# The last batch's gates, weights and mixing in the idle pass-1 banks, ahead of the tail of the batch in front of it

## The chip, the cores and the metric

One core of one Trainium2 chip. The metric is device microseconds of one execution of the program; the kernel is run several times and the median counts. One further execution is profiled.

## The reference

Sixteen batches of 512 rows with 128 features go through a graph-attention layer and then through a block of four heads with four experts each (head width 32). The kernel has one phase for each. The change is in the second phase only, and of that in what follows the attention:

```
sx   = x @ hl_w.T + hl_b                       # per head n, D = 32
att  = softmax(q k.T * sqrt(D) + causal)       # per head n and expert e
out  = att @ v, zero where sx == 0             # (s, e, d) per head
gs   = softmax(out . gate_w + gate_b, over e)  # gates, four experts
mixed= sum over e of out[e] * gs[e]
hn   = layernorm(mixed + resid) * ln_g + ln_b
hx   = relu(hn fc1) fc2 (masked where hn == 0)
hx   = layernorm(hx + hn) * fn_g + fn_b
fout = hx * softmax(hx @ fgate_w.T, over heads)
x    = x + fout
```

## The kernel before

The second phase (`phase_ffn`) is written out by hand for five engines. Each engine runs the same three loops: over batches, over the four heads `n`, and over 11 units `u`; in each unit it does its share of pass 1 of the current head (`scores_pass1`, `reduce`: the row maxima of the scores, in the two banks of `b_p1`), its share of pass 2 of the head in front (`scores_pass2`, exponentials, values, sums), and then whatever `between(bt, n, u)` places there. An engine does its instructions in exactly this order; all dependences between engines are counted semaphores. Everything is unrolled, and no planner changes the order.

What follows the attention is spread over the two batches behind the current one. In the loop turn of batch `bt`, `t1 = bt - 1` is the batch whose heads have just ended and `t2 = bt - 2` the one before it. So in the turn 16, in which no new batch is begun, t1 is batch 15 (the last, `B - 1`) and t2 is batch 14; in the turn 17 only t2 = 15 is left.

The steps for t1 (line numbers of the profile, from the kernel before):

- `n == 2`, u 0: PE multiplies the head outputs OT (DVE, L1072) by the gate weights into `b_sum` (L1346). u 1: ACT copies `b_sum` to SG (L1165). u 6: PE turns SG into the bank `b_tail` (`turn`, L1227). That turn waits for `lg2` of t2, as t2's last step uses the same bank.
- u 7 to n 3, u 0: DVE's `weights_1` to `weights_4` (L970 to L1008) and ACT's exponential gexp (L1168) make the softmax over experts from it.
- n 2 u 10, n 3 u 2, 4, 6: PE turns the four tiles of OT into `b_tail`, one after the other (`natural`, L1381). n 3, u 1, 3, 5, 7: DVE multiplies each by its weights (`weigh`, L1016, into one of two halves of `wo`) and so frees the bank. n 3, u 2, 4, 6, 8: POOL sums over the experts and adds the residual (`mix`, three instructions, L874, L879, L881). u 9: DVE starts the first layer norm with a row sum over all four tiles (`mean`, L1024).

The steps for t2 in the same turns:

- n 0 and n 1: the rest of the first layer norm, fc1, fc2, and the start of the second layer norm, with `rstd_b` on POOL (`power`, L885) at n 1, u 9.
- n 2, u 1: DVE multiplies by rstd_b into `fo` (L1105). u 3: PE turns fo into `b_tail` (L1227), ACT makes foT of it (L1187), POOL applies scale and bias (`affine`, L890 and L892). u 5: PE multiplies foT by fgate (L1369), DVE's `gate_1` makes lg2 (L1045, L1047), ACT its exponential. u 6: `gate_2` makes fgw (L1053 to L1057). u 8: POOL multiplies fo by fgw to `res` (L928).
- n 3, u 6: DVE adds the residual x1 to res (L1126), and SP stores it (L845).

In the turn 17 all of the t2 steps run once more for batch 15, with nothing beside them.

Of the kernel before, what the change touches and what calls it, by code (L numbers as in the profile page):

```python
# [12 lines left out]
P = 128  # L13
B, N, F = 16, 512, 128
T = N // P
# [698 lines left out]
def phase_ffn(nc, t, k, sig, stack):  # L714
# [97 lines left out]

    FIRST, LAST = 0, B + 2

    with nc.Block() as block:
        @block.sync
        def _(sp):
# [49 lines left out]
        def _(pool):  # L867
# [33 lines left out]
            def body(bt):  # L901
                t1, t2 = bt.shift(-1), bt.shift(-2)
                for n in range(NH):
                    begun, ending = Head(bt, n - 1), Head(bt, n - 2)
                    for u in range(UNITS):
                        if ending.real() and u < ADDS:
                            if u == 0 and begun.real():
                                pool.wait_ge(S["minus_max"], begun.g + 1)
                            add(ending, T + u)
                        if n == 0 and t2.real():  # L910
                            if u == 3:
                                power(var_a, rstd_a, S["var_a"], S["rstd_a"], t2)
                            if u == 9:
                                pool.wait_ge(S["relu"], t2.num + 1)
                                pool.wait_ge(S["pmT"], t2.num + 1)
                                nc.gpsimd.tensor_tensor(h1[:], h1[:], pmT[:], ALU.mult).then_inc(S["h1"], 1)  # L916
                        if n == 1 and t2.real():
                            if u == 3:
                                pool.wait_ge(S["y2"], t2.num + 1)
                                nc.gpsimd.tensor_tensor(y2T[:], y2T[:], fxT[:], ALU.add).then_inc(S["y2T"], 1)  # L920
                            if u == 9:
                                power(var_b, rstd_b, S["var_b"], S["rstd_b"], t2)
                        if n == 2 and u == 3 and t2.real():
                            affine(fo, k["fn_g"], k["fn_b"], S["fo_chain"], S["fo"], t2)
                        if n == 2 and u == 8 and t2.real():
                            pool.wait_ge(S["fgw"], t2.num + 1)
                            pool.wait_ge(S["fo"], t2.num + 1)
                            nc.gpsimd.tensor_tensor(res[:], fo[:], bcast(fgw[:], 2, D), ALU.mult).then_inc(S["scaled"], 1)  # L928
                        if n == 3 and t1.real() and u in (2, 4, 6, 8):
                            mix(t1, u // 2 - 1)  # L930

            run_batches(body, FIRST, LAST)
# [2 lines left out]
        def _(dve):  # L935
# [29 lines left out]
            def weights_1(tb):  # L965

                ch = Chain(dve, S["w_chain"], 5, tb.num)
                sg = b_tail[:].rearrange("p (t q r) -> p t q r", t=T, q=4)
                dve.wait_ge(S["sgT"], tb.num + 1)
                ch.step(nc.vector.reciprocal(rsum[:], sg[:, :, :, 0:NH].rearrange("p t e n -> p t n e")))  # L970
                ch.settle()
                g = b_tail[:].rearrange("p (g r) -> p g r", r=D)[:, :, 4:4 + NE * NE].rearrange("p g (f e) -> p g f e", f=NE)
                nc.vector.tensor_tensor(gprod[:], g, bcast(rsum[:].rearrange("p t n e -> p (t n) e"), 3, NE),
                                        ALU.mult).then_inc(S["sgT_read"], 1)

# [35 lines left out]
            def weigh(tb, i):  # L1011

                dve.wait_ge(S["weight"], tb.num + 1)
                dve.wait_ge(S["on"], tb.num * T + i + 1)
                wait(dve, S["mixed"], tb.num * T + i - 1)
                nc.vector.tensor_tensor(wo[:, i % 2].rearrange("p n e d -> p (n e) d"),  # L1016
                                        b_tail[:].rearrange("p (g d) -> p g d", d=D),
                                        bcast(weight[:, i], 2, D), ALU.mult).then_inc(S["on_used"], 1)


# [40 lines left out]
            def between(bt, n, u):  # L1061
# [28 lines left out]
                if n == 1 and t2.real():  # L1090
                    if u == 2:
                        dve.wait_ge(S["fc2"], t2.num + 1)
                        nc.vector.scalar_tensor_tensor(out=y2T[:], in0=b_tail[:], scalar=k["b2"][:], in1=pmT[:],
                                                       op0=ALU.add, op1=ALU.mult).then_inc(S["y2"], 1)
                    y2_h = b_tail[:].rearrange("p (g d) -> p g d", d=D)
                    if u == 6:
                        mean(y2_h, sum_b, S["y2n"], t2.num + 1, S["ln_b"], t2)
                    if u == 7:
                        centre(y2_h, sum_b, yc2, S["ln_b"], S["yc_b"], t2)
                    if u == 9:  # L1100
                        variance(fo[:], var_b, S["sq_b"], S["var_b"], S["ln_b2"], t2)
                if n == 2 and t2.real():
                    if u == 1:
                        dve.wait_ge(S["rstd_b"], t2.num + 1)
                        nc.vector.tensor_tensor(fo[:], yc2, bcast(rstd_b[:], 2, D), ALU.mult).then_inc(S["yn_b"], 1)  # L1105
                    if u == 5:
                        gate_1(t2)
                    if u == 6:
                        gate_2(t2)
                if n == 2 and t1.real():  # L1110
                    if u == 7:
                        weights_1(t1)
                    if u == 8:
# [1 line left out]
                    if u == 10:  # L1115
                        weights_3(t1)
                if n == 3 and t1.real():
                    if u == 0:
                        weights_4(t1)
                    if u in (1, 3, 5, 7):  # L1120
                        weigh(t1, u // 2)
                    if u == 9:
                        mean(mixed_h, sum_a, S["mixed"], (t1.num + 1) * T, S["ln_a"], t1)
# [19 lines left out]
        def _(act):  # L1143
            def between(bt, n, u):
# [17 lines left out]
                if n == 2 and t1.real():  # L1162
                    if u == 1:
                        act.wait_ge(S["gate_mm"], t1.num + 1)
                        nc.scalar.activation(SG[:], b_sum[:], ACT.Copy).then_inc(S["SG"], 1)  # L1165
                    if u == 9:
                        act.wait_ge(S["w_chain"], (t1.num + 1) * 5)
                        nc.scalar.activation(gexp[:], logit[:], ACT.Exp).then_inc(S["gexp"], 1)  # L1168
                if n == 0 and t2.real():
# [54 lines left out]
        def _(pe):  # L1224
# [73 lines left out]
            def between(bt, n, u):  # L1298
# [63 lines left out]
                if n == 2 and t2.real():  # L1362
# [3 lines left out]
                    if u == 5:  # L1366
# [2 lines left out]
                            ins = nc.tensor.matmul(b_tail[:, NH * i:NH * i + NH], foT[:, P * i:P * i + P], k["fgate"][:],  # L1369
                                                   start=True, stop=True, skip_group_check=True)  # L1370
                        ins.then_inc(S["fg"], 1)
                if n == 2 and t1.real() and u == 6:
                    pe.wait_ge(S["SG"], t1.num + 1)
                    wait(pe, S["lg2"], t1.num)
                    turn(b_tail, lambda i: SG[:, P * i:P * i + P]).then_inc(S["sgT"], 1)

                def natural(i):

                    pe.wait_ge(S["sgT_read"], t1.num + 1) if i == 0 else pe.wait_ge(S["on_used"], t1.num * T + i)
                    for h in range(NH):  # L1380
                        ins = nc.tensor.transpose(b_tail[:, P * h:P * h + P], OT[:, t1.par, h, P * i:P * i + P], ident[:])  # L1381
                    ins.then_inc(S["on"], 1)

                if n == 2 and t1.real() and u == 10:
                    natural(0)
                if n == 3 and t1.real() and u in (2, 4, 6):
                    natural(u // 2)


# [54 lines left out]
```

## Time and profile before

| | us |
|---|---|
| median of 3 runs | 1246.3 |
| lowest and highest | 1241.85, 1251.68 |
| the profiled execution | 1242.66 |
| its span, first to last instruction | 1240.9 |
| busy: PE / DVE / ACT / POOL | 1071.9 / 967.9 / 793.6 / 692.1 |
| mean granted TensorE clock | 0.949 |

The span is what the trace covers; the profiled execution's own time is a little longer. All times in the rows are microseconds from the span's start.

### The profile page before, as it was taken

The page shows a single profiled execution, that of the slowest core. Times are in us where ns is not written, and L with a number is a line of the kernel's source. Part 1 is how long each engine was busy: PE and PEld are TensorE (multiplying, and loading weights), DVE is VectorE, ACT ScalarE, POOL GpSimd, SP SyncE. Part 2 cuts the span into 40 slices and gives each one's busy share as a digit, 9 for nine tenths or more (in the row PEclk, how much of TensorE's full clock was granted, in tenths as well). Part 3 has the DMA queues.
Part 4 walks back from the last instruction along what each step waited for, and adds up shares of the span by engine and source line. Part 5 has one row for each costly group of instructions (what it writes and reads, how often), then busy time and mean ns, then how long its engine had stood idle before and what let it go on. Part 6 is the DMA issues. An engine that isn't in the chain of part 4 may idle for free.

```text
span 1240.9 us, 21938 instructions
## 1 busy us (share of the span) xinstructions
PE 1071.9 (86%) x7335; PEld 586.4 (47%) x7335; DVE 967.9 (78%) x2573; ACT 793.6 (64%) x1504; POOL 692.1 (56%) x615
## 2 busy tenths in 40 slices
PE   5787888699899999899999999999999899999843
PEld 3554454354445545454544454545455445544421
DVE  5997996566878787888888888888888888798542
ACT  5786886167576667666666766676667676666610
POOL 4676774023546555555565655556465656555653
PEclk9998999599999999998999999999999999999965
DMA  6322340676464747474736364656565564743000
GB/s 194 120 93 87 127 111 1 99 99 90 60 94 62 106 64 101 66 97 61 96 62 95 62 96 76 90 81 89 80 88 81 77 95 62 108 68 51 11 9 8
DMA packets 74528, 99.72 MB, mean 80 GB/s; under 512 B 8240, under 2 KB 35280, under 8 KB 74416
## 3 DMA queue, kind: packets, MB, share of 16 engines
q1 hardware_dynamic: 74416, 98.32, 48.9%
q8 instruction: 59, 0.97, 0.4%
q14 instruction: 53, 0.43, 0.1%
HBM read 21.36 MB, written 4.19 MB: 21 GB/s over the span
## 4 chain that ended last, share of the span: by engine, by line
PE 59%; DVE 20%; ACT 7%; issue 6%; POOL 5%; DMA 2%; SPq 0%; POOLq 0%; ACTq 0%; DVEq 0%
PE b_out L1280 12%; PE b_p L1239 12%; PE b_p L1260 8%; PE b_sum L1293 7%; DVE b_p L947 4%; ACT s_prob_j L1216 4%; PE b_tail L1227 3%; PE b_tail L1381 3%; PE b_hp L613 3%; PE b_p L1244 2%; POOL rstd L310 2%; DVE s_row_max L952 2%; DVE e L368 2%; DVE fo L1105 2%; ACT b_p L1199 1%
## 5 line engine op out<-in xcount | busy, mean ns | idle before, releaser
L947 DVE CUSTOM_DVE_ANT_0 b_p<-b_p,causal 128x512 f32<-128x512 f32 (+1 forms) x512 | 316.3, 634 | 80.1 <-PE b_p L1239 78.3
L899 POOL TENSOR_TENSOR s_prob<-s_prob,s_prob_j 128x512 f32<-128x512 f32 x192 | 254.4, 1348 | 206.4 <-DVE minus_max L961 134.7
L1216 ACT ACTIVATE s_prob_j<-b_p 128x512 f32<-128x512 f32 x384 | 226.3, 589 | 116.3 <-PE b_p L1260 115.7
L1216 ACT ACTIVATE s_prob<-b_p 128x512 f32<-128x512 f32 x256 | 152.7, 597 | 152.8 <-PE b_p L1260 150.0
L1239 PE MATMUL b_p<-KS,QS_low 96*128 96x256 f32 (+3 forms) x512 | 175.0, 400 | 9.5 <-DVE s_row_max L947 4.2
L952 DVE TENSOR_REDUCE s_row_max<-b_p 128x2 f32<-128x512 f32 (+1 forms) x192 | 131.7, 686 | 46.6 <-PE b_p L1244 46.1
L1260 PE MATMUL b_p<-QS_high,KS 98*128 98x512 f32 x320 | 146.1, 457 | 19.0 <-ACT b_p L1199 17.4
L1199 ACT ACTIVATE b_p<-causalT 128x512 f32<-128x512 bf16 x255 | 153.3, 601 | 8.2
L1239 PE MATMUL b_p<-KS,QS_high 96*128 96x256 f32 (+3 forms) x512 | 156.9, 363 | 1.2
L1239 PEld LDWEIGHTS b_p<-KS,QS_low 96*128 96x128 f32 x512 | 91.2, 198 | 124.7 <-issue 41.2
L1260 PE MATMUL b_p<-QS_low,KS 98*128 98x512 f32 x320 | 142.4, 445 | 7.5 <-ACT b_p L1199 5.2
L1239 PEld LDWEIGHTS b_p<-KS,QS_high 96*128 96x128 f32 x512 | 88.3, 190 | 85.6 <-DVE s_row_max L947 42.3
L1280 PE MATMUL b_out<-s_prob_j,V 128*32 128x384 f32 (+2 forms) x1536 | 115.7, 406 | 1.5 <-ACT s_prob_j L1216 1.5
L885 POOL TENSOR_TENSOR rstd_b<-var_b,neg_half 128x16 f32<-128x16 f32 x16 | 46.6, 2912 | 110.8 <-DVE var_b L1036 110.8
L1280 PE MATMUL b_out<-s_prob,V 128*32 128x512 f32 x512 | 68.8, 609 | 19.4 <-DVE OT L1072 19.4
L1260 PEld LDWEIGHTS b_p<-QS_high,KS 98*128 98x128 f32 x320 | 62.3, 195 | 48.5 <-ACT b_p L1199 37.6
L310 POOL TENSOR_TENSOR rstd<-var_eps,neg_half 128x8 f32<-128x8 f32 (+1 forms) x20 | 42.7, 2133 | 71.0 <-DVE var_eps L359 71.0
L916 POOL TENSOR_TENSOR h<-h,pmT 128x512 f32<-128x512 f32 x16 | 18.6, 1163 | 101.0 <-ACT h L1179 101.0
L947 DVE DVE_READ_ACCUMULATOR2_ANT s_row_max<- 128x1 f32 x512 | 72.0, 141 | 0.0
L1260 PEld LDWEIGHTS b_p<-QS_low,KS 98*128 98x128 f32 x320 | 62.9, 196 | 17.7 <-ACT b_p L1199 11.5
L613 PE MATMUL b_hp<-probT,hs 128*128 128x512 f32 x128 | 66.9, 634 | 3.3 <-DVE probT L380 3.3
L1280 PEld LDWEIGHTS b_out<-s_prob_j,V 128*32 128x32 f32 x1536 | 37.3, 111 | 67.6 <-issue 50.6
(171 smaller groups left out, 2080.3 us busy)
## 6 DMA issues: line engine op xcount, KB each, us to landing
QS_low<-q SPq DMA_DIRECT2D x96, 256.0 KB, 5.6
QS_high<-q SPq DMA_DIRECT2D x96, 256.0 KB, 6.7
adj<-in_adj SPq DMA_DIRECT2D x16, 1024.0 KB, 5.6
KS<-s SPq DMA_DIRECT2D x48, 256.0 KB, 5.6
live<-live SPq DMA_DIRECT2D x64, 128.0 KB, 9.0
x_all<-in_x SPq DMA_DIRECT2D x16, 256.0 KB, 5.8
out<-fo SPq DMA_DIRECT2D x16, 256.0 KB, 5.7
QS_low<-mrow SPq DMA_DIRECT2D x32, 16.0 KB
```

Source lines behind the costliest of these rows:

```text
L310: nc.gpsimd.tensor_tensor(both(rstd, a, c), both(var_eps, a, c), k["neg_half"][:, 0:T * (a + c)].rearrange("p (k t) -> p k t", t=T), ALU.p ...
L613: return nc.tensor.matmul(b_hp[:], hs[:, g.par, m, 0:F], probT[:, m], start=(m == 0), stop=(m == T - 1))
L885: nc.gpsimd.tensor_tensor(out[:], var[:], k["neg_half"][:], ALU.pow).then_inc(out_sem, 1)
L899: nc.gpsimd.tensor_tensor(to, to, prob_j[:, v - T], ALU.add).then_inc(S["added"], 1)
L947: nc.vector.tensor_tensor_reduce(out=src, in0=src, in1=k["causal"][:, N - width:N], scale=1.0, scalar=-3e38, op0=ALU.add, op1=ALU.max, acc ...
L952: nc.vector.tensor_reduce(row_max[:, h.n % 2, es[0]:es[0] + len(es), tile], src, AX.X, ALU.max).then_inc(S["p1_reduced"], 1)
L1199: nc.scalar.activation(b_p2[:, w % 2].rearrange("p (e q) -> p e q", e=NE), bcast(k["causalT"][:], 1, NE), ACT.Copy).then_inc(S["seeded"], 1)
L1216: nc.scalar.activation(prob(h, v).rearrange("p e q -> p (e q)"), b_p2[:, v % 2], ACT.Exp, scale=SCALE).then_inc(S["p2_exp"], 1)
L1239: ins = nc.tensor.matmul(bank[:, i], QS[h.n // 2][0:KROWS, h.n % 2, e, P * tile:P * tile + P], KS[0:KROWS, h.bt.par, h.n, 0:width], start= ...
L1260: ins = nc.tensor.matmul(bank, KS[:, h.bt.par, h.n, P * j:P * j + P], QS[h.n // 2][:, h.n % 2, :, P * i:P * i + P], start=not seeded, stop ...
L1280: ins = nc.tensor.matmul(b_out[D * e:D * e + D, P * j:N].rearrange("p (i q) -> p i q", q=P), V[:, h.bt.par, j, D * h.n:D * h.n + D], prob_ ...
L1293: ins = nc.tensor.matmul(b_sum[D * e:D * e + D, P * j:N].rearrange("p (i q) -> p i q", q=P), k["ones_n"][:, h.n], prob_of(h, j, e), start= ...
```

## The change

For the last batch alone (`t1.num == B - 1`), in the turn 16:

- The gate turn, and the four turns of OT, go to the two banks of `b_p1` instead of `b_tail`, alternately (`tail_bank`): the gate turn and tiles 1 and 3 to bank 0, tiles 0 and 2 to bank 1. Pass 1 has no more work then. The gate turn waits for the last pass-1 reduction in place of lg2, and a tile's turn waits for the reader of the same bank two steps earlier.
- PE does the gate turn and tile 0 at n 2, u 2, tile 1 at u 4, tiles 2 and 3 at n 3, u 4 and 6. In the code of u 2 they stand ahead of t2's turn of fo (u 3).
- DVE does `weights_1` and `weights_2` at n 2, u 0 (ahead of t2's product fo at u 1), `weights_3` and `weights_4` at u 2, `weigh` of tiles 0 and 1 at u 3 and 4 (ahead of t2's `gate_1`), of tiles 2 and 3 at n 3, u 5 and 7 (t2's add of x1 stays at u 6).
- ACT does gexp at n 2, u 2 instead of 9.
- POOL mixes tiles 0 and 1 at n 2, u 6 and 7 (behind t2's affine at u 3, ahead of its res at u 8), tiles 2 and 3 at n 3, u 6 and 8.

All other batches keep their order and their bank.

```diff
--- before.py
+++ after.py
@@ -812,6 +812,10 @@
 
     FIRST, LAST = 0, B + 2
 
+    def tail_bank(tb, i):
+
+        return b_tail[:] if tb.num < B - 1 else b_p1[:, i % 2]
+
     with nc.Block() as block:
         @block.sync
         def _(sp):
@@ -922,11 +926,13 @@
                                 power(var_b, rstd_b, S["var_b"], S["rstd_b"], t2)
                         if n == 2 and u == 3 and t2.real():
                             affine(fo, k["fn_g"], k["fn_b"], S["fo_chain"], S["fo"], t2)
+                        if n == 2 and t1.num == B - 1 and u in (6, 7):
+                            mix(t1, u - 6)
                         if n == 2 and u == 8 and t2.real():
                             pool.wait_ge(S["fgw"], t2.num + 1)
                             pool.wait_ge(S["fo"], t2.num + 1)
                             nc.gpsimd.tensor_tensor(res[:], fo[:], bcast(fgw[:], 2, D), ALU.mult).then_inc(S["scaled"], 1)
-                        if n == 3 and t1.real() and u in (2, 4, 6, 8):
+                        if n == 3 and t1.real() and u in ((2, 4, 6, 8) if t1.num < B - 1 else (6, 8)):
                             mix(t1, u // 2 - 1)
 
             run_batches(body, FIRST, LAST)
@@ -965,11 +971,11 @@
             def weights_1(tb):
 
                 ch = Chain(dve, S["w_chain"], 5, tb.num)
-                sg = b_tail[:].rearrange("p (t q r) -> p t q r", t=T, q=4)
+                sg = tail_bank(tb, 0).rearrange("p (t q r) -> p t q r", t=T, q=4)
                 dve.wait_ge(S["sgT"], tb.num + 1)
                 ch.step(nc.vector.reciprocal(rsum[:], sg[:, :, :, 0:NH].rearrange("p t e n -> p t n e")))
                 ch.settle()
-                g = b_tail[:].rearrange("p (g r) -> p g r", r=D)[:, :, 4:4 + NE * NE].rearrange("p g (f e) -> p g f e", f=NE)
+                g = tail_bank(tb, 0).rearrange("p (g r) -> p g r", r=D)[:, :, 4:4 + NE * NE].rearrange("p g (f e) -> p g f e", f=NE)
                 nc.vector.tensor_tensor(gprod[:], g, bcast(rsum[:].rearrange("p t n e -> p (t n) e"), 3, NE),
                                         ALU.mult).then_inc(S["sgT_read"], 1)
 
@@ -1014,7 +1020,7 @@
                 dve.wait_ge(S["on"], tb.num * T + i + 1)
                 wait(dve, S["mixed"], tb.num * T + i - 1)
                 nc.vector.tensor_tensor(wo[:, i % 2].rearrange("p n e d -> p (n e) d"),
-                                        b_tail[:].rearrange("p (g d) -> p g d", d=D),
+                                        tail_bank(tb, i + 1).rearrange("p (g d) -> p g d", d=D),
                                         bcast(weight[:, i], 2, D), ALU.mult).then_inc(S["on_used"], 1)
 
 
@@ -1099,6 +1105,15 @@
                         centre(y2_h, sum_b, yc2, S["ln_b"], S["yc_b"], t2)
                     if u == 9:
                         variance(fo[:], var_b, S["sq_b"], S["var_b"], S["ln_b2"], t2)
+                if n == 2 and t1.num == B - 1:
+                    if u == 0:
+                        weights_1(t1)
+                        weights_2(t1)
+                    if u == 2:
+                        weights_3(t1)
+                        weights_4(t1)
+                    if u in (3, 4):
+                        weigh(t1, u - 3)
                 if n == 2 and t2.real():
                     if u == 1:
                         dve.wait_ge(S["rstd_b"], t2.num + 1)
@@ -1107,7 +1122,7 @@
                         gate_1(t2)
                     if u == 6:
                         gate_2(t2)
-                if n == 2 and t1.real():
+                if n == 2 and t1.real() and t1.num < B - 1:
                     if u == 7:
                         weights_1(t1)
                     if u == 8:
@@ -1115,9 +1130,9 @@
                     if u == 10:
                         weights_3(t1)
                 if n == 3 and t1.real():
-                    if u == 0:
+                    if u == 0 and t1.num < B - 1:
                         weights_4(t1)
-                    if u in (1, 3, 5, 7):
+                    if u in ((1, 3, 5, 7) if t1.num < B - 1 else (5, 7)):
                         weigh(t1, u // 2)
                     if u == 9:
                         mean(mixed_h, sum_a, S["mixed"], (t1.num + 1) * T, S["ln_a"], t1)
@@ -1163,7 +1178,7 @@
                     if u == 1:
                         act.wait_ge(S["gate_mm"], t1.num + 1)
                         nc.scalar.activation(SG[:], b_sum[:], ACT.Copy).then_inc(S["SG"], 1)
-                    if u == 9:
+                    if u == (9 if t1.num < B - 1 else 2):
                         act.wait_ge(S["w_chain"], (t1.num + 1) * 5)
                         nc.scalar.activation(gexp[:], logit[:], ACT.Exp).then_inc(S["gexp"], 1)
                 if n == 0 and t2.real():
@@ -1369,21 +1384,35 @@
                             ins = nc.tensor.matmul(b_tail[:, NH * i:NH * i + NH], foT[:, P * i:P * i + P], k["fgate"][:],
                                                    start=True, stop=True, skip_group_check=True)
                         ins.then_inc(S["fg"], 1)
-                if n == 2 and t1.real() and u == 6:
+                if n == 2 and t1.real() and u == (6 if t1.num < B - 1 else 2):
                     pe.wait_ge(S["SG"], t1.num + 1)
-                    wait(pe, S["lg2"], t1.num)
-                    turn(b_tail, lambda i: SG[:, P * i:P * i + P]).then_inc(S["sgT"], 1)
+                    if t1.num < B - 1:
+                        wait(pe, S["lg2"], t1.num)
+                    else:
+                        pe.wait_ge(S["p1_reduced"], B * NH * UNITS)
+                    turn(tail_bank(t1, 0), lambda i: SG[:, P * i:P * i + P]).then_inc(S["sgT"], 1)
 
                 def natural(i):
 
-                    pe.wait_ge(S["sgT_read"], t1.num + 1) if i == 0 else pe.wait_ge(S["on_used"], t1.num * T + i)
+                    bank = tail_bank(t1, i + 1)
+                    if t1.num == B - 1:
+                        if i == 1:
+                            pe.wait_ge(S["sgT_read"], t1.num + 1)
+                        if i > 1:
+                            pe.wait_ge(S["on_used"], t1.num * T + i - 1)
+                    elif i == 0:
+                        pe.wait_ge(S["sgT_read"], t1.num + 1)
+                    else:
+                        pe.wait_ge(S["on_used"], t1.num * T + i)
                     for h in range(NH):
-                        ins = nc.tensor.transpose(b_tail[:, P * h:P * h + P], OT[:, t1.par, h, P * i:P * i + P], ident[:])
+                        ins = nc.tensor.transpose(bank[:, P * h:P * h + P], OT[:, t1.par, h, P * i:P * i + P], ident[:])
                     ins.then_inc(S["on"], 1)
 
-                if n == 2 and t1.real() and u == 10:
+                if n == 2 and t1.num == B - 1 and u in (2, 4):
+                    natural(u // 2 - 1)
+                if n == 2 and t1.real() and t1.num < B - 1 and u == 10:
                     natural(0)
-                if n == 3 and t1.real() and u in (2, 4, 6):
+                if n == 3 and t1.real() and u in ((2, 4, 6) if t1.num < B - 1 else (4, 6)):
                     natural(u // 2)
```

## Rows read from the trace of the kernel before

**Rows 1.** The page's 40 slices of the span, PE's busy share in tenths.

```profile
PE   5787888699899999899999999999999899999843
```

**Rows 2.** The chain that ended last, 1180 to 1241 us: start us, us, what.

```profile
1192.57 1.10 PE b_tail L1227 x4
...
1206.13 0.70 DVE sum_a L1024
...
1237.47 0.69 DVE fo L1126
```

**Rows 3.** PE's timeline, 1160 to 1241 us: start us, us, what, idle before.

```profile
1183.90 1.06 PE L1346 MATMUL b_sum<-OT,gate 128*32 128x512 f32 x8 [0.24 <-DVE OT L1072]
...
1188.61 0.65 PE L1227 MATMUL b_tail<-ident,fo 128*128 128x128 f32 x4 [3.64 <-DVE fo L1105]
...
1194.76 1.11 PE L1381 MATMUL b_tail<-ident,OT 128*128 128x128 f32 x4 [1.11 <-DVE gprod L973]
```

**Rows 4.** ACT in order of time, same stretch.

```profile
1185.04 0.60 ACT L1165 ACTIVATE h<-b_sum 128x512 f32<-128x512 f32 x1 [1.12 <-PE b_sum L1346]
...
1196.16 0.26 ACT L1168 ACTIVATE gexp<-logit 128x64 f32<-128x64 f32 x1 [3.49 <-DVE logit L989]
```

**Rows 5.** DVE in order of time, same stretch.

```profile
1161.62 0.68 DVE L952 TENSOR_REDUCE s_row_max<-b_p 128x4 f32<-128x512 f32 x1
...
1183.16 0.68 DVE L1072 TENSOR_TENSOR OT<-b_out,live 128x512 f32<-128x512 f32 x1
...
1187.86 0.69 DVE L1105 TENSOR_TENSOR fo<-wo,rstd_b 128x512 f32<-128x512 f32 x1 [3.02 <-POOL rstd_b L885]
...
1193.12 0.18 DVE L1057 TENSOR_TENSOR fgw<-ex,ei 128x16 f32<-128x16 f32 x1
...
1193.69 0.56 DVE L970 RECIPROCAL t_rsum<-b_tail 128x64 f32<-128x64 f32 x1 [0.39 <-PE b_tail L1227]
...
1195.90 0.22 DVE L989 TENSOR_TENSOR logit<-logit,lmax 128x64 f32<-128x64 f32 x1
...
1196.45 0.22 DVE L996 TENSOR_REDUCE gsum<-gexp 128x16 f32<-128x64 f32 x1 [0.32 <-ACT gexp L1168]
...
1197.25 0.22 DVE L1008 TENSOR_TENSOR weight<-gexp,t_rsum 128x64 f32<-128x64 f32 x1
...
1197.51 0.69 DVE L1016 TENSOR_TENSOR wo<-b_tail,weight 128x512 f32<-128x512 f32 x1
...
1202.02 0.68 DVE L1126 TENSOR_TENSOR fo<-fo,x_all 128x512 f32<-128x512 f32 x1
```

**Rows 6.** POOL in order of time, same stretch.

```profile
1184.92 2.91 POOL L885 TENSOR_TENSOR rstd_b<-var_b,neg_half 128x16 f32<-128x16 f32 x1 [3.83 <-DVE var_b L1036]
...
1189.35 1.27 POOL L890 TENSOR_TENSOR fo<-fo,fn_g 128x512 f32<-128x512 f32 x1 [1.52 <-PE b_tail L1227]
...
1190.70 1.26 POOL L892 TENSOR_TENSOR fo<-fo,fn_b 128x512 f32<-128x512 f32 x1
...
1193.38 1.05 POOL L928 TENSOR_TENSOR fo<-fo,fgw 128x512 f32<-128x512 f32 x1 [1.42 <-DVE fgw L1057]
...
1202.18 1.10 POOL L874 TENSOR_TENSOR half_sum<-wo 128x256 f32<-128x256 f32 x1 [0.16 <-DVE wo L1016]
...
1204.31 0.72 POOL L874 TENSOR_TENSOR half_sum<-wo 128x256 f32<-128x256 f32 x1
...
1205.64 0.45 POOL L881 TENSOR_TENSOR mixed<-mixed,resid 128x128 f32<-128x128 f32 x1
```

**Rows 7.** Two stretches: busy us per engine, PEclk, DMA share, GB/s.

```profile
1186.00:1190.00 4.00, 0.65 (x4) 0.42 (x4) 0.69 (x1) 0.70 (x1) 2.48 (x2) 1.00 0.00 0
...
1190.00:1194.00 4.00, 2.95 (x12) 2.49 (x12) 1.19 (x6) 0.30 (x2) 2.51 (x3) 0.50 0.00 0
```

**Rows 8.** L1126's 16 adds: shortest, median, longest duration in ns.

```profile
L1126 DVE TENSOR_TENSOR fo<-fo,x_all x16: 682/966/968, 390.6 to 1237.5; 128x512 f32<-128x512 f32 x16
```

**Rows 9.** DMA issues of the output: KB each, median us from issue to landing.

```profile
out<-fo SPq DMA_DIRECT2D x16, 256.0 KB, 5.7
```

## Prediction

> **What bounds the kernel now.** I read the busy slices first, then the chain of work that ended last, then the order of time on each engine in its last 60 us. In the slices [rows 1] PE is busy 80% or more through nearly all of the span from the ninth slice on and thins out only in the last two: up to about 1180 us the kernel is full of pass 1 and pass 2, and the change touches nothing there. The change can act only where batch 15 stands as the batch in front, that is from the gate matmul of batch 15 at 1183.90 [rows 3] to the end. The chain [rows 2] shows what ends last there: from 1192.57 it runs through batch 15's gate turn, its weights and its mixing, reaches the mean over batch 15's mixed rows at 1206.13, and from there it is a single dependent chain to the last store at 1240.9. So the question is only how much earlier that mean can start; the 34.8 us behind it are the same instructions in both kernels, with nothing beside them.
>
> Why is the mean so late? The copy SG of batch 15 ends at 1185.04 + 0.60 = 1185.64 [rows 4], but its turn starts on PE at 1192.57 [rows 2]: in between stands batch 14's tail, which holds the only bank, b_tail, until DVE has made lg2. That is 6.9 us of pure waiting. After it the four tiles go through the one bank in turns (turn 1.11 at 1194.76 and so on [rows 3], then weigh, 0.69 [rows 5]).
>
> **The change part by part.** All durations are those of the profiled execution: span 1240.9 us, its own time 1242.66, so 1.76 us lie around the span. The median of the three runs shown is 1246.3, which is 3.6 above it; I carry the difference over to the median.
>
> *Gate turn in a pass-1 bank.* It no longer waits for lg2. The new wait, for the last pass-1 reduction, was met more than 20 us earlier, at 1161.62 + 0.68 [rows 5]. The turn starts 0.08 after SG's end, as SG does after the gate matmul (1184.96 to 1185.04 [rows 3, 4]), at 1185.72, and takes 0.65 if the clock is still granted in full, as for the turn at 1188.61 [rows 3], or 1.11 as at 1194.76. Before, the granted clock was 1.00 (2.4 GHz) up to 1190 and 0.50 (1.2 GHz) after it [rows 7]; I take 0.65, so 1186.37. Reading that bank instead of b_tail I cost at nothing: DVE's 128x512 reduction from a pass-1 bank took 0.68, its 128x512 product from b_tail 0.69 [rows 5]. The bounds are 0.05 less or more for each.
>
> *Weights 1 and 2 ahead of batch 14's fo product.* From the reciprocal's start at 1193.69 to the end of the last subtraction, 1195.90 + 0.22, are 2.43 us [rows 5]. Begun at 1186.39 they end at 1188.82. DVE is idle there before (POOL computes batch 14's rstd_b, 1184.92 to 1187.83 [rows 6]), so most of this is hidden. But the fo product of batch 14 (L1105), which started at 1187.86 [rows 5], now queues behind it: 1188.83, a loss of 0.97 us for all of batch 14's tail. Who waits for it: PE's foT turn, then POOL's affine.
>
> *Weights 3 and 4, weigh 0 and 1.* ACT's gexp (0.26 us [rows 4]) is hidden behind the fo product (0.69, to 1189.52). Weights 3 and 4 take 1197.25 + 0.22 - 1196.45 = 1.02 [rows 5], to 1190.55. Tile 0 was turned on PE right behind the gate turn (second bank), so weigh 0 ends at 1191.25; weigh 1 needs the turn that stands behind foT's on PE, 1190.25 + 0.65 to 1.11, and ends by 1192.1. All of this is hidden behind POOL.
>
> *Batch 14's affine, then mix 0 and 1, on POOL.* Here is the new limit. The foT turn follows the fo product by 0.75 (1187.86 to 1188.61), the affine follows the turn by 0.74 (1188.61 to 1189.35): 1190.32. The affine takes 1190.70 + 1.26 - 1189.35 = 2.61, to 1192.93. A mix with POOL to itself takes 1205.64 + 0.45 - 1204.31 = 1.78; two of them end at 1196.49. The product res of batch 14 takes 1.05 [rows 6], to 1197.54. It needs fgw, which before ended 4.69 after the foT turn's start (1193.12 + 0.18 against 1188.61), so at about 1189.58 + 4.69 = 1194.3, plus up to 0.3 for the turn that PE does in between: covered by 1.9 us. If that cover is gone, res and everything behind it on POOL slip one for one.
>
> *Mix 2 and 3.* DVE adds x1 to res (L1126) while POOL goes on to mix 2. In the kernel before the same add met the same half_sum: half_sum 1.10 instead of 0.72, the mix 1204.31 - 1202.18 = 2.13 [rows 6], and the add has a median of 0.966 against 0.682 at its shortest [rows 8]. I take 2.13: 1199.67. DVE's weigh 3 stands behind that add: 1197.54 + 0.97 + 0.69 is 1199.2, just ahead of mix 3's turn. Mix 3 takes 1.78 and ends at 1201.45, and the mean starts at 1201.49.
>
> *Moved past and left.* The order on SP is untouched. The store of batch 14 is issued about 4 us earlier and has 5.7 us from issue to landing [rows 9]; who waits for it is ACT's square of batch 15 some 20 us later, so it costs nothing on either side. The wait for lg2 is gone, and what is late next is POOL.
>
> **The sum.** The mean moves from 1206.13 to 1201.49: 4.64 us gained. Span 1236.3, the profiled execution's time 1238.0, and on the median 1246.3 - 4.6 = 1241.7. Of the 6.9 us that the gate turn waited, 0.97 goes to batch 14's late product and the rest of the difference to POOL, which has the affine, res and four mixes in one line. Bounds: both turns at 1.11 cost 0.46 each, and all four mixes at 2.13 another 1.05, which leaves 2.7; a fo product that is not held back and a mix 2 that is not slowed give 6.0.
>
> **A rule about POOL and DVE.** The row: half_sum began 0.16 us into an add of 0.68 on DVE and took 0.38 longer than alone, of the 0.52 that were left of the add [rows 5, 6]. The Trainium skill (SBUF — State Buffer, "Who interferes with whom") says that a VectorE instruction with two SBUF inputs and a GpSimd instruction that reads SBUF exclude each other: whichever comes second is blocked until the first is done. By that rule the two last weight products, fgw and the add could each stand in POOL's line for their whole length, and the sum would be 1242.6 in place of 1241.7. The row bears out most of it, 0.38 of 0.52.
>
> **The rivals.**
> 1. *The whole advance arrives.* If POOL were not in line (mixes start as soon as weigh ends), the mean would move by the lead of the weights, 1197.47 to 1190.55 = 6.9 us: median 1239.4. Against it: the affine, res and mixes on POOL are 2.61 + 1.05 + 3 x 1.78 + 2.13 = 11.1 us that nobody else does.
> 2. *POOL is blocked by DVE.* Two weight products of 0.22, fgw 0.18 and the add 0.68 are 1.30 us of DVE work with two SBUF inputs inside POOL's line, of which I counted 0.35; with both turns at 1.2 GHz (0.9) the gain is 4.64 - 0.95 - 0.9 = 2.8: median 1243.5. For it: the 1.10 row; against: the clock was full when those turns would run.
> 3. *Slower: the head of DVE's queue.* Weights 1 of batch 15 now stand in front of batch 14's fo product and wait for PE, ACT and PE again. Before, a late OT of batch 15 had 6.9 us of cover (the SG wait); now each microsecond goes one for one into POOL's line. OT stood at 1183.16 [rows 5], the fo product was ready at 1187.86. It decides against the change from a gate turn 4.64 us later than I reckon, at 1191.0: with one of 6 us later the result is 1.4 us above before, 1247.7. Against it: OT of head 3 is paced by the same PE and ACT work as before, and nothing new stands before it.
> 4. *It does nothing*, if something else set the mean. Against it: the chain goes through the gate turn by its wait on lg2 without a break. 1246.3.
>
> **How the numbers follow.** Forecast (gain 3.5 to 5.5) 0.72; first rival 0.08; second 0.12; third 0.04; fourth 0.04. All five lie between 1239.4 and 1247.7, so what fills the range is the run to run spread: the three runs lie 4.5 below and 5.4 above their median, and the profiled one 3.6 below. I take 1235 to 1249. A measurement of this kernel tells about 1% (12.5 us) from no change. No case reaches that on either side by itself; only the spread could: faster 0.05, slower 0.04, same 0.91.
>
> **What would show it.** Right: in the profile after, the gate turn starts within 0.1 of SG's end; L1105 of batch 14 starts about 1 us later than its rstd_b; POOL runs without a gap of more than 0.2 us from the affine to the last mix in the order affine, mix, mix, res, mix, mix; the mean of batch 15 stands about 34.8 us before the end of the span; the slices before it are unchanged. Wrong: a gap on POOL before mix 2 or 3 (then weigh 2 or 3, or fgw, is late), mixes above 2.2 us (second rival), a gate turn far behind SG (third), or a time that differs from 1241.7 while the span behind SG is shorter as forecast (then the main part, which the change does not touch, has moved).

## The result and the profile after

The changed kernel takes 1239.74 us, the kernel before 1244.41 us beside it (medians): 4.7 us less, a ratio of 0.9956 with a 95% interval of 0.9939 to 0.9973. The forecast was 4.6 us less, with 0.91 for a whole time within about 1% of before. In a second comparison, on another chip, the ratio was 0.9953 (0.9934 to 0.9972).

The profiled execution's span is 1234.6 us against 1240.9, so 6.3 us less, which is more than the tail gave. The stretch that matters is measured better inside one trace: from the start of batch 15's gate matmul to the start of its mean (called the way below), and from there to the end.

| us | before | after | forecast |
|---|---|---|---|
| start of batch 15's gate matmul | 1183.90 | 1182.59 | 1183.90 |
| the way, gate matmul to mean | 22.23 | 17.27 | 17.59 |
| mean to the end of the span | 34.77 | 34.74 | 34.77 |

The way is 4.96 us shorter and the last chain is as long as before. The remaining 1.3 us lie in front of the gate matmul, where both kernels have the same instructions: in the eleven profiles of this study besides that of before, whose code up to there is the same, it starts anywhere from 1178.86 to 1186.82. That spread of 8 us would account for much of the spread between single runs of one kernel, which is larger than the gain; the two profiles of the changed kernel itself differ by 0.56 us there and by 0.01 on the way.

The chain that ended last, of the changed kernel (start us, us, what):

```profile
1182.59 1.11 PE b_sum L1361 x8
...
1183.72 0.61 ACT h L1180
...
1184.37 0.67 PE b_p L1242 x4
...
1187.48 0.61 DVE fo L1120
...
1188.88 1.27 POOL fo L894
...
1191.50 0.70 POOL half_sum L878
...
1193.25 0.69 POOL half_sum L878
...
1195.00 1.00 POOL fo L934
...
1196.01 0.69 POOL half_sum L878
...
1198.08 0.69 POOL half_sum L878
...
1199.86 0.70 DVE sum_a L1030
...
1231.20 0.69 DVE fo L1141
```

Against [rows 2] the wait for batch 14 is gone. The gate turn follows SG (1183.72 + 0.61) by 0.04. From 1188.88 to just ahead of 1199.86 the chain never leaves POOL: affine, mix, mix, res, mix, mix. So POOL is late now, as it was forecast.

POOL and DVE in order of time, changed kernel (start us, us, what, idle before):

```profile
1183.60 2.91 POOL L889 TENSOR_TENSOR rstd_b<-var_b,neg_half 128x16 f32<-128x16 f32 x1 [3.83 <-DVE var_b L1042]
...
1191.46 0.73 POOL L878 TENSOR_TENSOR half_sum<-wo 128x256 f32<-128x256 f32 x1
...
1194.96 1.05 POOL L934 TENSOR_TENSOR fo<-fo,fgw 128x512 f32<-128x512 f32 x1
...
1195.96 0.72 POOL L878 TENSOR_TENSOR half_sum<-wo 128x256 f32<-128x256 f32 x1
...
1196.77 0.78 POOL L883 TENSOR_TENSOR mixed<-half_sum 128x128 f32<-128x128 f32 x1
...
1198.04 0.72 POOL L878 TENSOR_TENSOR half_sum<-wo 128x256 f32<-128x256 f32 x1
```

```profile
1187.26 0.22 DVE L995 TENSOR_TENSOR logit<-logit,lmax 128x64 f32<-128x64 f32 x1
1187.40 0.68 DVE L1120 TENSOR_TENSOR fo<-wo,rstd_b 128x512 f32<-128x512 f32 x1
...
1188.80 0.23 DVE L1014 TENSOR_TENSOR weight<-gexp,t_rsum 128x64 f32<-128x64 f32 x1
...
1192.61 0.17 DVE L1063 TENSOR_TENSOR fgw<-ex,ei 128x16 f32<-128x16 f32 x1
...
1196.04 1.19 DVE L1141 TENSOR_TENSOR fo<-fo,x_all 128x512 f32<-128x512 f32 x1 [1.96 <-POOL fo L934]
...
1197.16 0.68 DVE L1022 TENSOR_TENSOR wo<-b_p,weight 128x512 f32<-128x512 f32 x1
```

From the affine to the last mix no POOL row of the trace has an idle time. The fo product, which stood at 1187.86 in [rows 5], starts at 1187.40, 0.89 us after rstd_b's end (1183.60 + 2.91); fgw ends at 1192.78, 2.2 us before res takes it; weigh 3 ends at 1197.84, only 0.20 us before mix 3. And the add of x1 (1196.04) lasted 1.19 in place of 0.68 [rows 5], while the half_sum beside it kept its 0.72 and the next POOL instruction grew to 0.78.

### The profile page after: what moved, and what is told of

Read it like the earlier page. It is cut to its first block, busy times and chain, and to the rows that moved or that the text cites. A ratio compares the mean times of both kernels' runs of the same rounds, so it can differ in the third digit from the quotient of the medians.

```text
span 1234.6 us, 21938 instructions
## 1 busy us (share of the span) xinstructions
PE 1070.5 (87%) x7335; PEld 586.4 (47%) x7335; DVE 966.0 (78%) x2573; ACT 792.9 (64%) x1504; POOL 692.2 (56%) x615
## 4 chain that ended last, share of the span: by engine, by line
PE 60%; DVE 19%; ACT 7%; issue 6%; POOL 5%; DMA 3%; SPq 0%; POOLq 0%; ACTq 0%; DVEq 0%
PE b_out L1295 12%; PE b_p L1254 12%; PE b_p L1275 8%; PE b_sum L1308 7%; DVE b_p L953 4%; ACT s_prob_j L1231 3%; PE b_tail L1242 3%; PE b_tail L1408 3%; PE b_hp L613 3%; PE b_p L1259 2%; DVE e L368 2%; DVE s_row_max L958 2%; POOL rstd L310 2%; DVE fo L1120 2%; ACT b_p L1214 1%
```

## The experiments

All are edits of the changed kernel unless said otherwise; of each edit the main lines are shown, and `...` stands for lines left out. The whole times differ by less than the runs of one kernel do, so the verdict of most rests on the way, taken from one execution of each. Where the instructions are the same it repeats (17.27 and 17.26), except that PE's clock can fall earlier, which in one run below added 0.46 us. The ways, from the same two rows of each trace (us):

```
kernel                        way    mean to end
before                       22.23   34.77
changed                      17.27   34.74
changed, second chip         17.26   34.79
banks only                   21.90   34.71
one bank                     17.27   34.78
POOL: one addition more      18.52   34.76
DVE: two row sums more       17.27   34.77
fo product first             18.69   34.77
fo first, affine waits       18.95   34.75
add of x1 later              17.40   35.18
mixes first                  15.07   34.72
mixes and weighings first    14.34   34.75
```

**The banks without the order.**

```diff
-                        if n == 2 and t1.num == B - 1 and u in (6, 7):
-                            mix(t1, u - 6)
...
-                if n == 2 and t1.num == B - 1:
-                    if u == 0:
-                        weights_1(t1)
-                        weights_2(t1)
...
-                if n == 2 and t1.real() and u == (6 if t1.num < B - 1 else 2):
+                if n == 2 and t1.real() and u == 6:
```

> The banks alone: the gate turn and the four tile turns of batch 15 go to the pass-1 banks, but every step stays at its place of the kernel before. Measured by the way from the start of batch 15's gate matmul to the start of its mean: 22.23 us before, 17.27 after. Theory (the order carries the gain, POOL's line ends last): the gate turn can start only behind the fgate matmuls of batch 14 on PE and weights 1 only behind batch 14's gate on DVE, so the way is 21.4 us, a gain of 0.8. Rival (the wait for lg2 and the single bank carried the gain): the way is under 18.5 us.

The way is 21.90, a gain of 0.33. Rows of this kernel (gate matmul, turn of fo, batch 14's fgate matmuls, gate turn, weights 1, mean):

```profile
1186.79 1.06 PE L1350 MATMUL b_sum<-OT,gate 128*32 128x512 f32 x8 [0.24 <-DVE OT L1076]
...
1191.50 1.12 PE L1231 MATMUL b_tail<-ident,fo 128*128 128x128 f32 x4 [3.64 <-DVE fo L1109]
...
1193.48 1.87 PE L1373 MATMUL b_tail<-fgate,fxT 128*128 128x4 f32 x8 [0.87 <-ACT fxT L1191]
...
1195.20 1.09 PE L1231 MATMUL b_p<-ident,h 128*128 128x128 f32 x4
...
1196.56 0.55 DVE L974 RECIPROCAL t_rsum<-b_p 128x64 f32<-128x64 f32 x1
...
1208.69 0.69 DVE L1028 TENSOR_REDUCE sum_a<-mixed 128x16 f32<-128x512 f32 x1 [2.69 <-POOL mixed L885]
```

The gate turn could go to a free bank and yet starts 8.4 us after the gate matmul, behind batch 14's fgate matmuls on PE; weights 1 starts where DVE is done with batch 14's gate (fgw, to 1196.64), though the gate turn had ended at 1196.29. The 0.5 us between 21.4 and 21.9 is PE's clock: the turn of fo took 1.12 here against 0.65 [rows 3], 0.47 more, and all of batch 14's tail stands on it. By themselves the banks bring 0.33 us here, and about 0.8 at the clock of the kernel before (an estimate, 0.33 + 0.47). That they are needed for the new order is argued from the code and not shown: no run has that order in `b_tail`.

**One bank instead of two.**

```diff
-        return b_tail[:] if tb.num < B - 1 else b_p1[:, i % 2]
+        return b_tail[:] if tb.num < B - 1 else b_p1[:, 0]
...
```

A tile's turn again waits for the reader of the tile in front.

> The changed order, but all turns of batch 15 in one pass-1 bank, so that each tile's turn waits for the reader of the tile in front. Theory (POOL's line ends last; turns and weighing have 1.5 to 2 us of cover): the way from the gate matmul to the mean stays at 17.3 us, within 0.2. Rival (the second bank is needed, the turns end last): the turn and the weighing of a tile follow each other without overlap, 1.11 + 0.69 + 0.15 for each of three tiles, and the way is over 18 us.

The way is 17.27, to the hundredth that of the changed kernel. The turns do wait for the weighings again, but all of that lies beside POOL. In this order the second bank buys nothing.

**One POOL instruction more, and two DVE instructions more.**

```diff
+                        if n == 2 and t1.num == B - 1 and u == 5:
+                            nc.gpsimd.tensor_tensor(pad[:], k["x1_all"][:, 0], k["x1_all"][:, 1], ALU.add)
```

> The changed kernel with one more addition on POOL, 128x512 of two inputs in on-chip memory, between batch 14's affine and batch 15's first mix, in the last batch alone. Theory (POOL's line has no slack): the way from the gate matmul to the mean grows by the length of that addition, 1.25 to 1.3 us, to 18.5. Rival (DVE's or PE's line ends last): it grows by less than 0.4.

```diff
+                    if u == 3:
+                        for i in range(2):
+                            nc.vector.tensor_reduce(pad[:, i], k["x1_all"][:, i].rearrange("p (g d) -> p g d", d=D), AX.X, ALU.add)
```

> The changed kernel with two more row sums on DVE, 0.69 us each, ahead of the first weighing of batch 15. Theory (DVE's weighing has 1.7 us of cover before POOL takes tile 0): the way stays at 17.3 us, within 0.2. Rival (DVE's line ends last): it grows by 1.4, to 18.6.

With the addition on POOL (first row, then the first half_sum) the way is 18.52, 1.25 more, the length of the instruction but for 0.02:

```profile
1189.60 1.27 POOL L931 TENSOR_TENSOR pad<-x_all 128x512 f32<-128x512 f32 x1
...
1190.82 0.75 POOL L879 TENSOR_TENSOR half_sum<-wo 128x256 f32<-128x256 f32 x1
```

With 1.27 us more on DVE the way is 17.27. The first weighing, now at 1186.41, is still done before the affine ends at 1187.78, and mix 0 follows the affine without a wait:

```profile
1185.22 1.27 DVE L1118 TENSOR_REDUCE pad<-x_all 128x16 f32<-128x512 f32 x2
...
1186.51 1.27 POOL L897 TENSOR_TENSOR fo<-fo,fn_b 128x512 f32<-128x512 f32 x1
...
1186.41 1.28 DVE L1023 TENSOR_TENSOR wo<-b_p,weight 128x512 f32<-128x512 f32 x2
...
1187.73 0.73 POOL L879 TENSOR_TENSOR half_sum<-wo 128x256 f32<-128x256 f32 x1
```

Together they tell the two theories apart: POOL's line has no slack, and DVE's has at least 1.27 us ahead of the first weighing. Ahead of the fo product, where POOL waits for DVE and PE, neither run tests it.

**Batch 14's fo product in front again.**

```diff
+                if n == 2 and t2.num == B - 2 and u == 0:
+                    dve.wait_ge(S["rstd_b"], t2.num + 1)
+                    nc.vector.tensor_tensor(fo[:], yc2, bcast(rstd_b[:], 2, D), ALU.mult).then_inc(S["yn_b"], 1)
                 if n == 2 and t1.num == B - 1:
...
-                    if u == 1:
+                    if u == 1 and t2.num != B - 2:
```

> The changed kernel with batch 14's fo product back in front of weights 1 of batch 15 on DVE. It undoes the one delay that the change puts on batch 14. Theory: the product starts right behind rstd_b, 0.9 us earlier, and the affine too, but weights 1 to 4 and the first weighing move later, to about 2 us later than now, and POOL then waits for the first weighing by about 1.1 us: the way from the gate matmul to the mean is 17.5 us, 0.2 to 0.4 longer. Rival (what the change lost is the delay of the fo product): the way is 16.4 us, 0.9 shorter.

The rival falls, since the way grows; but it grows by 1.42, not by 0.2 to 0.4. The rows (POOL's affine, 1188.48 and 1189.83; two small additions of weights 2 on DVE; the first mix):

```profile
1188.48 1.27 POOL L894 TENSOR_TENSOR fo<-fo,fn_g 128x512 f32<-128x512 f32 x1 [1.52 <-PE b_tail L1245]
...
1189.30 0.53 DVE L989 TENSOR_TENSOR logit<-logit,gate_b 128x64 f32<-128x64 f32 x1
...
1189.83 1.26 POOL L896 TENSOR_TENSOR fo<-fo,fn_b 128x512 f32<-128x512 f32 x1
...
1190.12 1.05 DVE L995 TENSOR_TENSOR logit<-logit,lmax 128x64 f32<-128x64 f32 x1
...
1193.32 0.73 POOL L878 TENSOR_TENSOR half_sum<-wo 128x256 f32<-128x256 f32 x1 [2.23 <-DVE wo L1022]
```

Elsewhere they take 0.22 each (the second one in [rows 5]). Here the first ends at 1189.83, the second at 1191.17, each 0.08 after one of the affine's two instructions has ended (1189.75 and 1191.09). They wait the affine out, for 0.31 and 0.83 us, and that is 1.14 of the 1.2 us by which I was off. POOL then idles for 2.23 us.

**The same, with the affine held back until weights 2 is done.**

```diff
+                            if t2.num == B - 2:
+                                pool.wait_ge(S["w_chain"], B * 5)
                             affine(fo, k["fn_g"], k["fn_b"], S["fo_chain"], S["fo"], t2)
```

> The kernel with batch 14's fo product in front of weights 1, and now POOL's affine of batch 14 waits until weights 2 of batch 15 is done. Theory (there the affine held up the two small additions of weights 2, 0.53 and 1.05 us in place of 0.22 each): they take 0.22 again and the way from the gate matmul to the mean falls from 18.69 to 18.1 us, although the affine starts later. Rival (the additions are slow for another reason, or the affine's late start costs as much): they stay above 0.4 or the way is 18.7 or more.

```profile
1191.75 0.22 DVE L991 TENSOR_TENSOR logit<-logit,gate_b 128x64 f32<-128x64 f32 x1
...
1192.57 1.26 POOL L894 TENSOR_TENSOR fo<-fo,fn_g 128x512 f32<-128x512 f32 x1 [3.15 <-DVE logit L997]
...
1193.35 0.56 DVE L1013 TENSOR_TENSOR gexp<-gexp,ginv 128x64 f32<-128x64 f32 x1
...
1193.91 1.26 POOL L896 TENSOR_TENSOR fo<-fo,fn_b 128x512 f32<-128x512 f32 x1
...
1193.95 1.31 DVE L1016 TENSOR_TENSOR weight<-gexp,t_rsum 128x64 f32<-128x64 f32 x1
```

The two small instructions of weights 2 take 0.22 again, as theory had it. But the way is 18.95, as the rival had it: the affine now meets the products of weights 4, which take 0.56 and 1.31 in place of 0.22 and end 0.08 and 0.09 after the affine's two instructions. I moved the collision instead of removing it. Both kernels show the mechanism. In the changed kernel the same four instructions fall into POOL's pause between rstd_b (to 1186.51) and the affine (1188.88): they start at 1186.75, 1187.26, 1188.54 and 1188.80 and take 0.22 or 0.23 each. Only the last one reaches into the affine, by 0.15 us; it came first, and the affine kept its 1.27.

**The add of x1 out of the mixing.**

```diff
-                if n == 3 and u == 6 and t2.real():
+                if n == 3 and u == 6 and t2.real() and t2.num != B - 2:
...
+                if n == 0 and u == 3 and t2.num == B - 1:
+                    dve.wait_ge(S["scaled"], B - 1)
...
```

> The changed kernel with batch 14's addition of x1 to res (DVE) taken out of the second half of the mixing, to the next turn, while POOL computes rstd_a. Theory (POOL and DVE hold each other up there): mix 2 takes 1.78 in place of 2.08, and the way from the gate matmul to the mean is 16.95 us, 0.3 shorter. Rival (mix 2 is long for another reason): 17.3 us.

The way is 17.40. Rows (turn of fo on PE; the first instructions of mix 2 and mix 3; the add at its new place, and rstd_a beside it):

```profile
1192.37 1.12 PE L1247 MATMUL b_tail<-ident,fo 128*128 128x128 f32 x4 [2.68 <-DVE fo L1120]
...
1200.65 0.72 POOL L878 TENSOR_TENSOR half_sum<-wo 128x256 f32<-128x256 f32 x1
...
1202.40 0.72 POOL L878 TENSOR_TENSOR half_sum<-wo 128x256 f32<-128x256 f32 x1
...
1207.13 0.68 DVE L1146 TENSOR_TENSOR fo<-fo,x_all 128x512 f32<-128x512 f32 x1
...
1207.30 3.29 POOL L889 TENSOR_TENSOR rstd_a<-var_a,neg_half 128x16 f32<-128x16 f32 x1 [3.12 <-DVE var_a L1042]
```

Mix 2 takes 1202.40 - 1200.65 = 1.75 in place of 2.08, so the 0.33 is there. In this execution the turn of fo ran at 1.2 GHz, 1.12 in place of 0.66, which costs 0.46: 17.27 - 0.33 + 0.46 = 17.40. And the add held up rstd_a (3.29 in place of 2.91), so that the last chain is 0.4 us longer. The reason holds, but what the edit gains on the way it loses behind the mean.

**The mixes first on POOL.**

```diff
+                            if u == 6 and t2.num == B - 1:
+                                before = t2.shift(-1)
+                                pool.wait_ge(S["fx"], t2.num + 1)
+                                affine(fo, k["fn_g"], k["fn_b"], S["fo_chain"], S["fo"], before)
...
-                        if n == 2 and u == 3 and t2.real():
+                        if n == 2 and u == 3 and t2.real() and t2.num != B - 2:
...
-                        if n == 2 and u == 8 and t2.real():
+                        if n == 2 and u == 8 and t2.real() and t2.num != B - 2:
...
+                if n == 0 and u == 9 and t2.num == B - 1:
+                    dve.wait_ge(S["scaled"], B - 1)
...
```

> The changed kernel with POOL's line in another order: the four mixes of batch 15 first, batch 14's affine and res behind rstd_a and the fx product of batch 15, where POOL is idle; the addition of x1 and the store of batch 14 follow there. Theory (POOL's line ends last, and of its 10.6 us the affine's 2.6 and the 1.0 of res need not stand in front): the mixes begin at the end of the first weighing, the way from the gate matmul to the mean is 14.6 us, 2.7 shorter, the stretch from the mean to the end stays at 34.7, and the time is 0.2% under the changed kernel's: a ratio to the kernel before of 0.993 to 0.995. Rival (the mean is held by something else): the way stays over 16.5 us. Third way: the affine and res collide with the last chain, whose 34.7 us grow by 1 to 3 us, and nothing is gained.

> The changed kernel itself, on the same chip, for the comparison: way 17.3 us, ratio to the kernel before 0.996, from the tail alone.

The ratio to the kernel before is 0.9941 (0.9920 to 0.9961); the changed kernel beside it has 0.9953 (0.9934 to 0.9972), so by time the two are not told apart. The way is 15.07 and the last chain 34.72: the affine and res of batch 14 cost nothing in the gaps of the last chain. The rows (turn of fo, first instruction of mix 0, fgw, first instruction of mix 2) show why it is not 14.6:

```profile
1191.77 1.11 PE L1254 MATMUL b_tail<-ident,fo 128*128 128x128 f32 x4 [2.68 <-DVE fo L1127]
...
1193.45 0.72 POOL L878 TENSOR_TENSOR half_sum<-wo 128x256 f32<-128x256 f32 x1 [3.32 <-DVE wo L1029]
...
1196.74 0.29 DVE L1070 TENSOR_TENSOR fgw<-ex,ei 128x16 f32<-128x16 f32 x1
...
1197.71 0.72 POOL L878 TENSOR_TENSOR half_sum<-wo 128x256 f32<-128x256 f32 x1 [0.71 <-DVE wo L1029]
```

POOL waited 0.71 us ahead of mix 2. Its weighing stood behind batch 14's fgw on DVE, which in turn waited for the fgate matmuls. Most of that is PE's clock in this execution: the turn of fo took 1.11 in place of 0.66, and DVE's first step behind the fgate matmuls came 9.44 us after the gate matmul (1195.65 - 1186.21) and not 8.94 as in the changed kernel (1191.53 - 1182.59). Without these 0.50 us the way would be about 14.6 (an estimate), as expected; the order on DVE accounts for the other 0.2.

**Turns and weighings ahead of batch 14's gate as well** (an edit of the kernel with the mixes first).

```diff
-                    if u in (3, 4):
-                        weigh(t1, u - 3)
+                    if u == 3:
+                        weigh(t1, 0)
+                    if u == 4:
+                        for i in range(1, T):
+                            weigh(t1, i)
...
-                    natural(u // 2 - 1)
+                    natural(u - 2)
+                    natural(u - 1)
```

> The kernel with the mixes first, and now all four tile turns of batch 15 ahead of batch 14's fgate matmuls on PE and all four weighings ahead of batch 14's gate on DVE. Theory (the 0.71 us for which POOL waited ahead of mix 2 there was the third tile's turn behind the fgate matmuls): the four mixes run without a gap, the way from the gate matmul to the mean is 14.3 us against 15.07, and the last chain stays at 34.7; the ratio to the kernel before is 0.992 to 0.995. Rival (batch 14's gate, now later, holds the mean or the end): the way stays at 15 us or the last chain grows.

The ratio is 0.9920 (0.9895 to 0.9945), the way 14.34, the last chain 34.75. The mixes run without a gap, 1.75 each:

```profile
1189.97 0.73 POOL L878 TENSOR_TENSOR half_sum<-wo 128x256 f32<-128x256 f32 x1 [3.33 <-DVE wo L1029]
...
1197.05 0.69 DVE L1037 TENSOR_REDUCE sum_a<-mixed 128x16 f32<-128x512 f32 x1 [1.07 <-POOL mixed L885]
```

This version is faster than the kernel before, and the trace has its tail 2.93 us shorter than the changed kernel's. The intervals of the whole times of the two overlap, so by time alone the step from the changed kernel to this one is not shown. Of the 0.73 us between the two kernels with the mixes first, 15.07 and 14.34, some 0.5 is the clock of the first one's execution, as said above; by that estimate the order brings the rest, about 0.2.

## Why the prediction was right, and which step was not

**The limit and its order: right.** The gate turn 0.04 after SG, the fo product late, POOL without a gap through affine, mix, mix, res, mix, mix, and an unchanged last chain all stand in the trace. The one instruction more on POOL (+1.25) and the two on DVE (0.00) show that from the affine on POOL is what is late, not only that it is busy; the kernel with the mixes first shows it from the other side.

**The sum: 4.96 us on the way against 4.64.** The 0.32 us come in small pieces. The affine started 6.29 us after the gate matmul and not 6.42, mostly because the fo product begins before the subtraction in front of it has ended (1187.40 against 1187.26 + 0.22). The mixes and res follow each other at 1.75 and 1.00 us, where I had 1.78 and 1.05 from rows that ended the line; mix 2 took 2.08 for 2.13.

**The add against mix 2: right in sum, wrong in place.** I expected half_sum at 1.10 and the add at 0.97. On the chip POOL was first: half_sum kept 0.72, the add was held to 1.19, and then held POOL's next instruction to 0.78. Which one comes second decides who pays.

**The rule on POOL and DVE bites harder than I granted.** I left its full price out of the sum and gave it to the second rival, though the row bore out 0.38 of 0.52. In the kernels with the fo product first four small DVE instructions each ended 0.08 or 0.09 us after a POOL instruction that had started before them. By the Trainium skill (SBUF — State Buffer, "Who interferes with whom") the second is blocked until the first is done. These traces agree, up to 1.09 us for an instruction of 0.22. For POOL's power they do not (last section), and there the measurement decides.

Where POOL came second it lost what was left of DVE's instruction less 0.13 or 0.14 us: 0.38 of 0.52 in the row, 0.32 of 0.46 against the add of the changed kernel (to 1197.23, against the POOL instruction at 1196.77), 0.52 of 0.66 with the banks only, 0.38 of 0.51 for rstd_a with the add later, and nothing of the 0.15 us by which the last weight product reached into the affine. So the 0.14 us that my row lacked were no weakness of the rule. The changed kernel escaped it because its weights fall into POOL's pause, as said above.

**The step that failed: the upper bound of 6.0 us.** It took the late fo product as a loss of 0.97 us that could be had back with all else unchanged. The delay itself is there (0.89 us behind rstd_b), but undoing it made the way 1.42 us longer: the weights then run beside the affine and are held up by 1.14 us, and even less those 1.14 us the way would be 17.55 (an estimate), not under 17.27. In this order the late product is what keeps the weights clear of the affine.

**The rivals.** The first (the whole advance, 6.9 us) was kept back by POOL's line: with POOL's order changed the way is 7.16 us shorter than before, and 7.89 with the weighings ahead too. Of the second only the add came about, and the sum had it: mix 2 took 0.33 us more than mix 0 and mix 1, the weight products and fgw cost POOL nothing, and both turns took 0.66. The third did not come about; its 1191.0, moreover, is where a gate turn 4.64 us late would end, and such a turn would start at 1190.36. The fourth is excluded by the way.

**The time.** The measured 1239.74 lies 2.0 us under the 1241.7 that was forecast, and the median of before lies 1.9 us under the one that I started from. The difference between the kernels was forecast within 0.1 us on the medians, closer than their interval can tell.

## What to carry to other kernels

When a wait at the end of a program is removed, add up what each engine still has to do in order between there and the next join: here one engine's 10.9 us, not the freed 6.9, set the gain. Give the idle resource and the order of work separate experiments, since here the free banks alone brought 0.33 us (some 0.8 at an equal clock) and the order the rest. Older work that need not be done first can go into the gaps of the last serial chain, where it cost nothing here.

## What the runs showed of the hardware

- The turn of fo took 0.65 to 0.66 us in some executions and 1.11 or 1.12 in others (banks only, add later, mixes first). In the last two PE's instructions and gaps from batch 15's gate matmul up to that turn are those of the changed kernel within 0.01 us, so what PE did in that stretch does not alone decide when the granted clock goes from 2.4 to 1.2 GHz. It added 0.46 us to the way with the add later and, by the estimate above, about 0.5 with the mixes first.
- The power on POOL (rstd_b, 2.91 us for 16 elements per partition) did not hold up a DVE instruction with two inputs in on-chip memory that started 0.76 us into it. In the changed kernel (POOL's row, then DVE's; the last of fourteen such pairs in this trace, all with 0.17 or 0.18 on DVE):

```profile
1130.75 2.91 POOL L889 TENSOR_TENSOR rstd_b<-var_b,neg_half 128x16 f32<-128x16 f32 x1 [6.51 <-DVE var_b L1042]
```

```profile
1131.51 0.17 DVE L967 SCALAR_TENSOR_TENSOR minus_max<-s_row_max,minus_max 128x16 fp32r<-128x16 f32 x1
```

Where a DVE add came first, by 0.17 us, the power was 0.38 us longer (1207.13 and 1207.30 above). In these traces POOL's affine over a 128x512 tile held such DVE instructions up to its end, and the power did not.
